# Pair choice in two halves, look-ups at 16 points of a node tile, and a test of rising destinations in a graph and product-key kernel

## The chip, the cores and the metric

The kernel runs on one core of a Trainium2 chip. The metric is the device time of one execution in microseconds. All data are float32; indices are int32.

## What is computed

A graph layer and then a product-key memory layer, each added to its input. There are 1250 nodes of width 512 and 21250 edges, sorted by destination. Cut to what matters, with the mish activation m * tanh(softplus(m)):

```python
xn = layernorm(x)
h = mish(concat([xn[src], xn[dst], edge_attr]) @ W1 + b1)      # per edge, 1088 -> 512
agg = segment_sum(mish(h @ W2 + b2), dst, 1250)
u = mish(concat([xn, agg]) @ W3 + b3)
x = x + layernorm(xn + u @ W4 + b4) * gamma + beta
xf = layernorm(x)
q = (xf @ Wq + bq).reshape(-1, 8, 128)                         # 8 heads
s1t, i1 = top_k(q[..., :64] @ keys[:, 0].T, 8)                 # of 256 keys
s2t, i2 = top_k(q[..., 64:] @ keys[:, 1].T, 8)
scores, best = top_k(s1t[..., :, None] + s2t[..., None, :], 8) # 8 of 64 pairs
idx = i1 * 256 + i2                                            # of the best pairs
vals = relu(xf . w_down[idx]) * softmax(scores)
x = x + sum(vals * w_up[idx])                                  # 64 pairs per node
```

Every node so needs 64 rows of `w_down` and 64 of `w_up`. The two tables lie side by side as `w_du`, so one row of a gather is 1024 numbers, 4 KB.

## The kernel before

The nodes are padded to 1280 and cut into NT = 10 tiles of R = 128 rows, the edges into ET = 170 tiles of 128, of which tile t holds the edges t, 170 + t, 340 + t and so on. Within a tile the destinations are therefore 170 places apart in the sorted list. Each engine has its own program in each block; the order of the work on it is written out by hand, and semaphores join the engines.

**First block (0 to some 100 us).** For each node tile VectorE computes the statistics (`stats`, `normal`), TensorE transposes (`turn`) and multiplies with two parts of W1, ScalarE and VectorE copy the two results (`keep_p`, `keep_q`), SyncE stores them as the tables P and Q (`store`). GpSimd (POOL) fills the two sums `agg` with zeros. Beside that `doubles(t)` on VectorE looks for repeated destinations in each edge tile: 17 comparisons of 128x128 per node tile (L297) against a row of destinations that SyncE spreads to all partitions (`load_row`, L168). It also writes `sidx`, the scatter indices with repeats sent to a dummy row. The counts are added (L322), summed over the partitions by a product (L355), and the result chooses between two forms of the edge block.

**Second block (to some 960 us).** `edges(True)` where no tile has a repeat, else `edges(False)`, which adds rows of equal destination with a product first. Per edge tile: two gathers, two matrix products, two activations and a scatter that adds.

**Last block (from some 973 us).** For node tile t, `run_tiles` runs a function `tile` on every engine: t = 0 and 1 written out, 2 to 7 in a loop, 8 and 9 written out. Node tile t's 64 pairs are consumed while the look-ups for tile t+1 (`look`) and the graph layer's node part for tile t+2 (`node`) are made in between. The steps are placed by a head counter h from 0 to 7, with eight pairs j in each:

- POOL: waits for the indices of the tile (`f_idx`), then gathers pair j into ring slot j % 24 (L746) once the product of the slot's last user is done (`f_pe`). The slots start anew with each tile, so pair j of 0 to 15 waits for pair 48 + j of the tile before.
- VectorE: for each pair one multiply with sum (L1009) over the gathered row. In h = 1 to 4 it looks up two heads after the eight pairs (`look_up_head`, L932 and L936: best 8 of 256 twice), after h = 5 `finish` (L952 to L976) chooses 8 of 64 pair sums for all heads, makes the indices (L970) and the probabilities. `NODE_PARTS` places a part of the node work after each h, `output(t-1)` (L986) adds tile t-1's result after h = 1.
- ScalarE: for each pair a diagonal matrix of the value (L869), up to eight ahead of the product. Ahead of the pairs of h: `look_up_head` (L796, copies queries and adds the bias), `keep_xf` at h = 2, `keep_x2` at h = 4, node parts, `exps` at h = 6. `keep_x2(t+1)` (L810) copies into the slot of `xr` from which tile t-1 was stored, and waits for that store (`f_out`).
- TensorE: for each pair one product of the diagonal with the gathered `w_up` rows, summed in PSUM (L1137). Ahead of the pairs of h = 1 to 4 it makes `queries` (L1081) for two heads and then `scores` (L1093) for the same two. `transposed`, `node_Tx`, `node_T`, `node_w3x` and `node_w3` stand at h = 1, `node_T2` and `node_w4` at h = 4.
- SyncE: loads for tile t+2, then the store of tile t-1 (L717), which waits for `output`.

Of the kernel before, what the change touches and what calls it, by code (L numbers as in the profile page):

```python
# [5 lines left out]
def gnn_peer_kernel(nc, x, src_cols, dst_cols, dst_row, ea_t, W1, b1, W2, b2, W3, b3, W4, b4,  # L6
# [32 lines left out]
    DSLOTS = 8  # L39
    RING = 24  # L40
# [3 lines left out]
    with ctx:  # L44
# [40 lines left out]
        cnt = sb("cnt", [R, ET])  # L85
# [49 lines left out]
        rows0, at = carve(at, 128, 2, CPT * R)  # L135
        rows0 = rows0.bitcast(i32)
# [3 lines left out]
        dc, at = carve(at, R, CPT)  # L140
        dd, at = carve(at, R, CPT)
        mm, at = carve(at, R, CPT)
        hit, at = carve(at, R, 4, R)
# [11 lines left out]
        with nc.Block() as block:  # L155

            @block.sync
            def _(sp):
# [7 lines left out]
                def load_row(t):  # L166
                    need(sp, n_dup, (t - 1) * CPT)
                    sp.dma_start(rows0[:, t % 2, :],  # L168
                                 dst_row[0:1, t * (CPT * R):(t + 1) * (CPT * R)]
                                 .to_broadcast([128, CPT * R])).then_inc(n_row[t % 2], 16)  # L170

# [13 lines left out]
                load_row(0)  # L185
                for t in range(3, NT):
                    load_x(t)
                load_row(1)
                for t in range(NT):
                    store(t)  # L190
                    if t + 2 < NT:
                        load_row(t + 2)
# [73 lines left out]
            def _(dve):  # L266
# [22 lines left out]
                def doubles(t):  # L289

                    dve.wait_ge(n_sx, t + 1)
                    dve.tensor_copy(dc[:, :], dstf[:, t * CPT:(t + 1) * CPT]).then_inc(n_dc, 1)
                    dve.wait_ge(n_dc, t + 1)
                    dve.wait_ge(n_row[t % 2], 16 * (t // 2 + 1))
                    for k in range(CPT):
                        need(dve, n_dup, t * CPT + k - 3)
                        dve.scalar_tensor_tensor(  # L297
                            hit[:, k % 4, :], rows0[0:R, t % 2, k * R:(k + 1) * R], dc[:, k:k + 1],
                            before[0:R, 0:R], ALU.is_equal, ALU.mult,
                            accum_out=cnt[:, t * CPT + k:t * CPT + k + 1]).then_inc(n_dup, 1)  # L300
                    dve.tensor_scalar(dd[:, :], dc[:, :], -1.0, dummy[:, 0:1], ALU.mult, ALU.add).then_inc(n_dd, 1)
                    dve.wait_ge(n_dup, (t + 1) * CPT)
# [26 lines left out]
            def _(pe):  # L329
# [10 lines left out]
                for t in range(NT):  # L340
                    if t + 1 < NT:
                        turn(t + 1)
# [268 lines left out]
        with nc.If(two_of_a_node == 0):  # L611
            edges(True)
# [571 lines left out]
```

## Time and profile before

| what | value |
|---|---|
| median of 3 runs | 2003.71 us (2001.88 to 2009.07) |
| the profiled execution | 2004.14 us |
| its span, first to last instruction | 2002.4 us |
| mean granted TensorE clock | 0.963 of full speed |
| busy: TensorE / VectorE / ScalarE / POOL | 89% / 74% / 55% / 68% |
| HBM read / written | 465.94 MB / 60.76 MB |

The span is the time between the first and the last instruction that the profiler saw; 1.7 us of the execution lie around it. A TensorE that counts as busy is not at its peak, since the ends of matmuls are modelled, and a few matmul records can be missing. The DMA share is the mean over the core's 16 DMA engines. One float32 product of 128x128 by 128x512 shows as two records.

### The profile page before, as it was taken

What the parts mean: (1) busy time and instruction counts of PE and PEld (TensorE: products, weight loads), DVE (VectorE), ACT (ScalarE), POOL (GpSimd) and SP (SyncE); (2) the same over time, 40 slices, a digit from 0 to 9 for tenths busy, and PEclk for the clock granted to TensorE, in tenths of its full rate; (3) what the DMA queues carried; (4) which work ended last, traced back from release to release, by engine and by line L of the source; (5) the groups of instructions that cost most, each with busy time, mean ns of one, the idle gap of its engine ahead of it and who ended that gap; (6) DMA issues with size and microseconds to landing.
All of it is one profiled execution on the core that took longest, in us unless ns stands there. A gap on an engine that the chain in (4) does not pass through costs nothing.

```text
span 2002.4 us, 27124 instructions
## 1 busy us (share of the span) xinstructions
PE 1780.3 (89%) x5262; PEld 817.4 (41%) x5262; DVE 1489.4 (74%) x3846; ACT 1099.6 (55%) x1779; POOL 1360.4 (68%) x1186
## 2 busy tenths in 40 slices
PE   7868999999999999999479899989798979898887
PEld 3323444444444444444144454535353534354322
DVE  6865878888878888877166878777868786878865
ACT  1166999999999999999222333333233332333332
POOL 2065888888888888886117577767675767676775
PEclk9988999999999999999799999999899999999999
DMA  9786888888888888886219799989897999798998
GB/s 339 285 281 135 172 167 170 171 166 169 172 167 169 172 166 169 172 167 125 50 51 399 287 407 353 408 327 409 332 406 293 404 340 403 300 400 326 390 387 337
DMA packets 177610, 527.82 MB, mean 264 GB/s; under 512 B 22142, under 2 KB 33278, under 8 KB 176096
## 3 DMA queue, kind: packets, MB, share of 16 engines
q0 software_dynamic: 145600, 475.08, 76.4%
q1 hardware_dynamic: 29488, 47.25, 6.7%
q10 hardware_dynamic: 2416, 4.46, 0.6%
q14 instruction: 86, 0.70, 0.1%
q8 instruction: 20, 0.33, 0.1%
HBM read 465.94 MB, written 60.76 MB: 263 GB/s over the span
## 4 chain that ended last, share of the span: by engine, by line
PE 28%; DVE 9%; issue 7%; DMA 3%; POOL 2%; ACT 2%; DVEq 0%; POOLq 0%; ACTq 0%; SPq 0%
PE bank L1137 15%; PE bank L1034 4%; PE bank L1081 4%; PE bank L1093 4%; DMA wide<-in_w_du,w 2%; POOL wide L746 2%; DVE wide L1009 2%; PE bank L1028 1%; DVE wide L910 1%; DVE w L961 1%; DVE wide L968 1%; DVE wide L966 1%; DVE w L969 1%; DVE w L956 1%; DMA wide<-agg_d 1%
## 5 line engine op out<-in xcount | busy, mean ns | idle before, releaser
L746 POOL DMA_INDIRECT wide<-in_w_du,w x620 | 657.5, 1060 | 343.3 <-issue 143.4
L1137 PE MATMUL bank<-wide 128*128 128x512 f32 x1240 | 585.4, 621 | 85.9 <-ACT wide L869 81.8
L604 PE MATMUL bank<-w,wide 128*128 128x512 f32 x1360 | 622.0, 600 | 0.0
L1009 DVE SCALAR_TENSOR_TENSOR wide<-wide,w 128x512 f32<-128x512 f32 x620 | 435.9, 751 | 101.5 <-DMA wide<-in_w_du,w 90.4
L1137 PEld LDWEIGHTS bank<-wide 128*128 128x128 f32 x1240 | 234.9, 197 | 424.4 <-issue 218.0
L869 ACT ACTIVATE wide<-ident,w 128x128 f32<-128x128 f32 x640 | 232.8, 398 | 317.4 <-DVE wide L1009 305.6
L604 PEld LDWEIGHTS bank<-w,wide 128*128 128x128 f32 x1360 | 245.8, 191 | 308.6 <-issue 308.3
L464 POOL DMA_INDIRECT agg_d<-wide x170 | 289.6, 1704 | 67.8 <-issue 27.2
L450 POOL DMA_INDIRECT wide<-P_d,wide x170 | 204.8, 1205 | 136.6 <-DVE wide L536 85.8
L561 DVE SCALAR_TENSOR_TENSOR wide<-wide 128x1024 f32<-128x1024 f32 (+1 forms) x174 | 209.1, 1202 | 63.0 <-ACT wide L494 62.8
L491 ACT ACTIVATE wide<-wide 128x1024 f32<-128x1024 f32 (+1 forms) x174 | 179.4, 1031 | 97.7 <-DVE wide L522 89.6
L450 POOL DMA_INDIRECT wide<-Q_d,wide x170 | 173.8, 1022 | 52.0 <-issue 52.0
L522 DVE TENSOR_TENSOR wide<-bank,b 128x512 f32<-128x512 f32 x170 | 116.9, 688 | 104.8 <-PE bank L604 104.8
L494 ACT ACTIVATE wide<-wide,ln 128x1024 f32<-128x1024 f32 (+1 forms) x174 | 194.3, 1117 | 0.0
L500 ACT ACTIVATE wide<-wide 128x1024 f32<-128x1024 f32 (+1 forms) x174 | 178.0, 1023 | 2.6 <-DVE wide L550 2.6
L483 ACT ACTIVATE wide<-wide 128x1024 f32<-128x1024 f32 (+1 forms) x174 | 178.7, 1027 | 0.1
L796 ACT ACTIVATE wide<-bank,bqc 128x128 f32<-128x128 f32 x80 | 29.4, 367 | 254.4 <-PE bank L1081 254.4
L581 PE MATMUL bank<-ident,wide 128*128 128x128 f32 x680 | 107.6, 281 | 47.7 <-DVE wide L561 27.3
L581 PEld LDWEIGHTS bank<-ident,wide 128*128 128x128 f32 x680 | 78.5, 142 | 164.3 <-DVE wide L561 67.5
L550 DVE TENSOR_SCALAR wide<-wide 128x1024 f32<-128x1024 f32 (+1 forms) x174 | 121.9, 701 | 5.0 <-ACT wide L491 4.9
L531 DVE TENSOR_TENSOR wide<-wide 128x512 f32<-128x512 f32 x170 | 120.6, 710 | 5.9
L529 DVE TENSOR_TENSOR wide<-bank,wide 128x512 f32<-128x512 f32 x170 | 115.9, 682 | 8.5 <-DMA wide<-Q_d,wide 8.2
(113 smaller groups left out, 1575.9 us busy)
## 6 DMA issues: line engine op xcount, KB each, us to landing
wide<-in_dst_row SPq DMA_DIRECT2D x10, 1088.0 KB, 10.0
wide<-in_w_du,w POOLq DMA_INDIRECT x620, 7.1
agg_d<-wide POOLq DMA_DIRECT2D x22, 256.0 KB, 18.9
wide<-in_ea_t SPq DMA_DIRECT2D x85, 64.0 KB, 3.4
wide<-in_x SPq DMA_DIRECT2D x20, 256.0 KB, 7.8
wide<-agg_d SPq DMA_DIRECT2D x20, 256.0 KB, 8.5
w1a<-in_W SPq DMA_DIRECT2D x4, 1024.0 KB, 11.5
wide<-P_d,wide POOLq DMA_INDIRECT x170, 4.4
```

The costliest lines, as they stand in the source:

```text
L450: pool.indirect_dma_start(out=G[:, k, m, :], out_offset=None, in_=table, in_offset=bass.IndirectOffsetOnAxis(ap=gix[:, m, k:k + 1], axis=0 ...
L464: pool.indirect_dma_start(out=agg_d[t % 2], out_offset=bass.IndirectOffsetOnAxis(ap=six[:, k:k + 1], axis=0), in_=H[:, k, D:2 * D] if plai ...
L483: act.activation(v, v, ACT.Ln, bias=1.0).then_inc(e_ln, 1)
L491: act.activation(U[:, p % 2, lo:hi], X[:, p % 4, lo:hi], ACT.Exp).then_inc(e_u, 1)
L494: act.activation(v, v, ACT.Exp, bias=ln2[0:R, :], scale=-1.0).then_inc(e_r, 1)
L561: dve.scalar_tensor_tensor(H[:, p % HS, lo:hi], V[:, p % 2, lo:hi], 1.0, X[:, p % 4, lo:hi], ALU.subtract, ALU.mult, reverse0=True).then_i ...
L581: last = pe.transpose(Tb[t % 2][:, 128 * k:128 * k + R], H[:, t % HS, 128 * k:128 * (k + 1)], ident[0:R, 0:R])
L604: last = pe.matmul(Wb[t % 2][0:R, :], hT[:, t % 2, k, 0:R], w2[:, k, :], start=(k == 0), stop=(k == KC - 1))
L746: pool.indirect_dma_start(out=ring[k], out_offset=None, in_=w_du, in_offset=bass.IndirectOffsetOnAxis(ap=idx[:, s, j:j + 1], axis=0), boun ...
L869: act.activation(dg[:, j % DSLOTS, 0:R], ident[0:R, 0:R], ACT.Relu, scale=inner[:, s, j:j + 1]).then_inc(f_dg, 1)
L1009: dve.scalar_tensor_tensor(junk[:, j % 2, :], ring[j % RING][:, 0:D], prob[:, s, h, k:k + 1], xc[:, s, :], ALU.mult, ALU.mult, accum_out=i ...
L1137: pe.matmul(banks[s][0:R, :], dg[:, j % DSLOTS, 0:R], ring[j % RING][:, D:2 * D], start=(j == 0), stop=(j == PICKS - 1)).then_inc(f_pe, 1)
```

## The change

1. **First block.** `doubles`, `load_row` and their buffers go. Instead a third small load brings the destinations shifted by one partition, and VectorE compares neighbouring partitions in four instructions (`rising`). The product over the partitions moves to node tile 1 and the result to a PSUM bank of tile 2. If all destinations rise from partition to partition there is no repeat, and `edges(True)` takes its scatter indices from `dsti`. Else a new block `resolve` does what `doubles` did, ahead of `edges(False)`.
2. **Last block, placement.** The head counter gives way to 16 points g with four pairs each. A head is looked up at each of the points 1, 2, 4, 5, 8, 9, 10, 11, and on TensorE its `scores` follow its own `queries`. The node parts are placed anew on all engines.
3. **Last block, `finish` in two halves** of four heads, after points 6 and 12, with `exps` in two halves at points 7 and 13. POOL waits for the first half of the indices ahead of pair 0 and for the second ahead of pair 32. Ahead of the loop the first half is made after head 3.
4. **`output` and `keep_x2`.** `output(t-1)` stands after point 3 (pair 15), `keep_x2(t+1)` ahead of the pairs of point 3.
5. **The last tile's gathers** fetch 112 rows instead of 128 (98 are used).

```diff
+    LAST_ROWS = -(-(OUT - (NT - 1) * R) // 16) * 16
...
-                load_row(0)
+                sp.dma_start(dstn[0:R - 1, :], dst_cols[1:R, :]).then_inc(c_idx, 16)
...
+                def rising():
+                    dve.wait_ge(c_idx, 48)
+                    dve.tensor_copy(dstf[:, :], dsti[:, :]).then_inc(n_sx, 1)
+                    dve.tensor_copy(dnf[0:R - 1, :], dstn[0:R - 1, :]).then_inc(n_sx, 1)
+                    dve.wait_ge(n_sx, 2)
+                    dve.tensor_tensor(falls[0:R - 1, :], dstf[0:R - 1, :], dnf[0:R - 1, :], ALU.is_ge).then_inc(n_sx, 1)
+                    dve.wait_ge(n_sx, 3)
+                    dve.tensor_reduce(cnts[0:R - 1, :], falls[0:R - 1, :], AX, ALU.add).then_inc(n_cs, 1)
...
-                    doubles(t)
...
                     keep_q(t)
+                    if t == 0:
+                        dve.wait_ge(n_any, 1)
+                        dve.tensor_scalar(shared[:, :], pq_bank(2, 1)[0:1, 0:1], 1.0, None, ALU.min).then_inc(n_sh, 1)
...
+                            goal = dsti if plain else sidx
+                            dve.tensor_copy(six[:, k:k + 2], goal[:, bass.ds(t + 4 * i, 2)]).then_inc(e_sci, 1)
...
+        HH = HEADS // 2
+        GROUP = 4
+        GROUPS = PICKS // GROUP
+        LOOK_AT = (1, 2, 4, 5, 8, 9, 10, 11)
...
-                    wait_alone(pool, f_idx, t + 1)
                     for j in range(PICKS):
                         k = j % RING
+                        if j % (PICKS // 2) == 0:
+                            wait_alone(pool, f_idx, 2 * t + 1 + j // (PICKS // 2))
...
+                        n = R if look else LAST_ROWS
...
+                    for g in range(GROUPS):
+                        if look and g == 0:
                             transposed(t + 1)
+                        if node and g == 1:
                             node_first(t + 2)
+                        if node and g == 8:
+                            node_h(t + 2)
+                        if look and g in LOOK_AT:
+                            look_up_head(t + 1, LOOK_AT.index(g))
+                        if look and g == 2:
                             keep_xf(t + 1, 1 - s)
+                        if look and g == 3:
                             keep_x2(t + 1, 1 - s, i + s)
...
+                        if look and g in (7, 13):
+                            exps(t + 1, int(g == 13))
...
+                NODE_AT = {0: node_sum, 4: node_x, 5: node_clamp, 7: node_mish, 10: node_y, 13: node_x2, 14: node_xf}
...
                 for h in range(HEADS):
                     look_up_head(0, h)
-                    if h == 4:
+                    if h == HH - 1:
+                        finish(0, 0, 0)
                         node_sum(1)
-                finish(0, 0)
+                finish(0, 0, 1)
...
+                        if look and g in LOOK_AT:
+                            look_up_head(t + 1, LOOK_AT.index(g))
+                        if node and g in NODE_AT:
+                            NODE_AT[g](t + 2)
+                        if g == 3 and (not static(t) or t > 0):
                             output(t - 1, 1 - s)
+                        if look and g in (6, 12):
+                            finish(t + 1, 1 - s, int(g == 12))
...
+                        if look and g in LOOK_AT:
+                            queries(t + 1, LOOK_AT.index(g))
+                        if node and g == 2:
                             node_w3x(t + 2)
+                        if look and g in LOOK_AT:
+                            scores(t + 1, LOOK_AT.index(g))
+                        if node and g == 3:
                             node_w3(t + 2)
+                        if node and g == 9:
                             node_w4(t + 2)
```

## Rows read from the trace of the kernel before

**Rows 1.** The page's part 2: GB/s in 40 slices of 50 us
```profile
GB/s 339 285 281 135 172 167 170 171 166 169 172 167 169 172 166 169 172 167 125 50 51 399 287 407 353 408 327 409 332 406 293 404 340 403 300 400 326 390 387 337
```

**Rows 2.** Timeline of POOL: start, us, engine line op out<-in [idle before <-releaser]
```profile
1322.93 1.33 POOL L746 DMA_INDIRECT wide<-in_w_du,w  x1 [0.31 <-issue]
1332.02 1.46 POOL L746 DMA_INDIRECT wide<-in_w_du,w  x1 [7.76 <-PE bank L1137]
...
1427.46 1.45 POOL L746 DMA_INDIRECT wide<-in_w_du,w  x1 [7.77 <-PE bank L1137]
```

**Rows 3.** Timeline of TensorE in one node tile of the loop
```profile
1277.47 1.95 PE L1081 MATMUL bank<-wide,wq 128*128 128x128 f32 x16
1279.35 2.37 PE L1093 MATMUL bank<-keys,wide 64*128 64x256 f32 x8
...
1304.92 3.70 PE L1034 MATMUL bank<-w1a,wide 128*128 128x512 f32 x8
1308.46 13.04 PE L1137 MATMUL bank<-wide 128*128 128x512 f32 x30
...
1329.07 16.27 PE L1137 MATMUL bank<-wide 128*128 128x512 f32 x32 [6.71 <-ACT wide L869]
```

**Rows 4.** Timeline of VectorE in the same tile: a look-up, and finish
```profile
1280.96 0.77 DVE L932 MAX8 w<-bank 128x8 f32<-128x256 f32 x2 [1.84 <-PE bank L1093]
...
1282.43 0.75 DVE L932 MAX8 w<-bank 128x8 f32<-128x256 f32 x2
...
1317.00 0.31 DVE L952 CAST w<-w 128x128 f32<-128x128 uint32 x1
...
1317.98 1.11 DVE L956 MAX8 w<-w 128x8 f32<-128x64 f32 x8 [0.15 <-DVE w L953]
...
1327.82 0.75 DVE L1009 SCALAR_TENSOR_TENSOR wide<-wide,w 128x512 f32<-128x512 f32 x1
```

**Rows 5.** Timeline of ScalarE in the same tile: a copy of queries, a diagonal
```profile
1279.54 0.37 ACT L796 ACTIVATE wide<-bank,bqc 128x128 f32<-128x128 f32 x1 [0.53 <-PE bank L1081]
...
1328.61 0.40 ACT L869 ACTIVATE wide<-ident,w 128x128 f32<-128x128 f32 x1 [8.86 <-DVE wide L1009]
```

**Rows 6.** Window of 2 us: PE, PEld, DVE, ACT, POOL busy, granted clock, DMA, GB/s
```profile
1330.00:1332.00 2.00, 2.00 (x4) 0.88 (x3) 2.00 (x7) 1.19 (x4) 0.00 (x0) 0.50 0.00 0
```

**Rows 7.** The addition of tile t-1, its store, and all stores' time to landing
```profile
1271.51 0.68 DVE L986 TENSOR_TENSOR wide<-bank,wide 128x512 f32<-128x512 f32 x1
...
1272.38 0.37 SPq L717 DMA_DIRECT2D out<-wide  x1
...
DMA to landing us min/median/max: 5.6/6.0/6.0
```

**Rows 8.** Groups by line: busy us, mean ns of one, of 512 and 64 elements
```profile
L966 DVE TENSOR_TENSOR wide<-w,iota 128x512 f32<-128x512 uint32 x20 | 13.9, 693 | 2.0
...
L959 DVE TENSOR_TENSOR w<-w 128x64 f32<-128x64 f32 x10 | 2.3, 235 | 1.0
```

**Rows 9.** TensorE: first product of tile 0, products behind finish in tiles 0, 8
```profile
1064.64 1.55 PE L1137 MATMUL bank<-wide 128*128 128x512 f32 x3 [2.17 <-ACT wide L869]
...
1142.25 8.81 PE L1137 MATMUL bank<-wide 128*128 128x512 f32 x16 [4.75 <-ACT wide L869]
...
1899.31 21.08 PE L1137 MATMUL bank<-wide 128*128 128x512 f32 x43 [9.04 <-ACT wide L869]
```

**Rows 10.** Timeline of POOL: the last gather of the kernel
```profile
1990.13 1.00 POOL L746 DMA_INDIRECT wide<-in_w_du,w  x1 [0.31 <-issue]
```

**Rows 11.** First block: TensorE products of two node tiles, its test, the last store
```profile
24.29 7.03 PE L350 MATMUL bank<-w1a,wide 128*128 128x512 f32 x16
...
31.60 7.03 PE L350 MATMUL bank<-w1a,wide 128*128 128x512 f32 x16
...
98.17 0.58 PE L355 MATMUL bank<-cnts,ones 128*128 128x1 f32 x2 [4.20 <-DVE cnts L322]
...
98.74 0.32 SPq L176 DMA_DIRECT2D P_d<-wide  x1
```

More of the change, by code:

```diff
@@ L134, in gnn_peer_kernel @@
         zero, at = carve(at, R, D)
-        rows0, at = carve(at, 128, 2, CPT * R)
-        rows0 = rows0.bitcast(i32)
+        dnf, at = carve(at, R, ET)
+        falls, at = carve(at, R, ET)
         st, at = carve(at, R, 2, 6)
@@ L342, in _ @@
                         turn(t + 1)
+                    if t == 1:
+                        pe.wait_ge(n_cs, 1)
+                        pe.matmul(pq_bank(2, 1)[:, 0:1], ones[0:R - 1, :], cnts[0:R - 1, :],
+                                  start=True, stop=True).then_inc(n_any, 1)
+                    if t == 2:
+                        pe.wait_ge(n_sh, 1)
                     pe.wait_ge(n_xt, t + 1)
@@ L352, in _ @@
                     last.then_inc(n_mm, 1)
-                pe.wait_ge(n_cs, 1)
-                pe.wait_ge(n_xt, NT)
-                pe.matmul(banks[0][:, 0:1], ones[:, :], cnts[:, :], start=True, stop=True).then_inc(n_any, 1)
         LAG = 4
@@ L612, in gnn_peer_kernel @@
+        not_rising = nc.values_load(shared[:, :], min_val=0, max_val=1)
+        with nc.If(not_rising == 0):
             edges(True)
         with nc.Else():
+            resolve()
             edges(False)
@@ L835, in _ @@
                         keep_x2(0, 0, 0)
+                        exps(0, 0)
                 node_first(1)
-                exps(0)
+                exps(0, 1)
                 node_rest(1)
@@ L949, in link @@
                         ins.then_inc(f_fin, 1)
[L950 to L955 removed]
+                        wait_alone(dve, f_fin, q * FIN + n[0])
@@ L956, in finish @@
+                    dve.wait_ge(f_top, tq * HEADS + (part + 1) * HH)
+                    dve.tensor_copy(topf[:, hs], topi[:, hs])
+                    link(dve.tensor_tensor(comb4[:, hs], top[:, hs, 0, :].unsqueeze(3).to_broadcast(H3),
+                                           top[:, hs, 1, :].unsqueeze(2).to_broadcast(H3), ALU.add))
+                    for h in heads:
                         last = dve.max(out=best[:, h, :], in_=comb[:, 64 * h:64 * (h + 1)])
                     last.then_inc(f_m2, 1)
-                    wait_alone(dve, f_m2, tq + 1)
@@ L959, in finish @@
-                    link(dve.tensor_tensor(ex, best, best[:, :, 0:1].to_broadcast([R, HEADS, TOPK]), ALU.subtract))
-                    for h in range(HEADS):
+                    wait_alone(dve, f_m2, q + 1)
+                    link(dve.tensor_tensor(ex[:, hs], best[:, hs], best[:, hs, 0:1].to_broadcast([R, HH, TOPK]),
+                                           ALU.subtract))
+                    for h in heads:
                         last = dve.max_index(pos[:, h, :], best[:, h, :], comb[:, 64 * h:64 * (h + 1)])
```

196 lines of the change are left out of this document (86 added, 110 removed).

## Prediction

> **What bounds the kernel now.** I read the page's GB/s line first, then the timelines of POOL, TensorE, VectorE and ScalarE over one node tile of the last stage, then the windows of the clock. The last half of the span is that stage: ten node tiles of 64 gathers of 512 KB. The rate swings between some 409 and some 326 GB/s with a period of one tile [rows 1]: full for most of a tile, then a hole. POOL shows the hole: a gather every 1.31 us, once per tile nothing for 7.8 us, and 95.4 us from one first gather to the next [rows 2]. The gather that ends the hole waits for a ring slot, which the product of pair 48 frees, and that product waits for `finish`, which holds VectorE for 10.8 us [rows 4] and leaves TensorE idle for 6.7 [rows 3].
>
> So it looks like a DMA bound with a hole. But TensorE has hardly any room of its own. Its work of a tile by [rows 3]: 64 products at 0.86 us (30 records, 13.04 us) are 55; eight heads of queries (0.94) and scores (1.15) are 16.7; three node products of 3.53 (1304.92 to 1308.46) are 10.6; four sets of transposes, some 0.45 each, 1.8. That is **84 us**. Add the 6.7 idle and about 1.8 for the low clock behind it (granted 0.50 at 1330 to 1332 [rows 6], the next 3.6 us or so at 1.2 instead of 2.4 GHz), and only some 3 us of 95.4 are waits for gathers. DMA or POOL alone would need 64 x 1.31 to 1.37 = 84 to 87 us. Both chains are nearly equal, so the question is what the new order adds to TensorE's idle time.
>
> **The rules of the walk** (all from rows of before). P, a product: 0.86. Q: 0.94; S: 1.15; W: 3.53. A look-up starts 1.6 us after its scores (1279.35 to 1280.96) and takes 1.47 (to 1282.43). VectorE does a pair in 0.67 (its 0.75 overlap); from a pair's start (1327.82) the diagonal starts 0.79 later and the product 1.25 later [rows 3 to 5]. In before, queries of two heads stand together, so ScalarE's copy of the first hides behind the second. Now a head's scores follow its own queries: the copy starts 0.19 after, lasts 0.37, plus 0.06: **0.62 bare per head**, except head 1, where the node's W stands between.
>
> **Half a finish.** Seven of its operations have 512 elements; at 256 each takes 0.43 instead of 0.69 (line between 64 and 512 elements [rows 8]): -1.8. The eight maxima (1.11 us) and eight index searches halve: -1.4. Small ones -0.2. So 10.8 - 3.4 = **7.4 us per half**, bounds 5.4 (exact half) and 8.5. VectorE pays 4 us more per tile; its own total stays near 79, below TensorE's.
>
> **A new wait.** `keep_x2(t+1)` overwrites a slot of `xr` and waits until the store of tile t-1 has landed. `output(t-1)` stays behind pair 15. The copy moves from ahead of pair 32 to ahead of **pair 12**. Queued behind it on ScalarE are the diagonals 12 to 15, for which TensorE waits; SyncE has only that store to issue. Landing takes 5.6 to 6.0 us, issue 0.87 after the addition starts [rows 7]. I take 6.0; it is this very transfer. Its other bound is a wait fully hidden.
>
> **Walk of one tile of the loop**, from scores of head 1 (us, TensorE):
> - To point 4: VectorE 1.6 + 1.47 + four pairs 2.7 + addition and issue 0.9 = 6.7, landing 12.7, copy and diagonal 1.0: product 12 at 13.7. TensorE is ready at 1.15 + 3.44 + 3.53 = 8.1, so it waits 5.6. Then 3.44 + 1.8 for the clock: 18.9.
> - Points 4, 5 to scores of head 3: Q, 0.62, S, 4P, Q, 0.62 = 7.7: 26.6.
> - Scores 3 to product 28 runs over VectorE: 1.6 + 1.47 + 0.3 + 2.7 + 7.4 + 1.25 = 14.7, where TensorE has 8.0 of work: idle 6.7. Then 3.44 + 1.8 + transposes 0.43: 47.0.
> - Points 8 to 11: 3 x (Q, 0.62, S, 4P) 18.45 + W 3.53 + Q, 0.62 = 23.5: 70.5.
> - Scores 7 to product 52 the same way, VectorE 0.5 late from `node_y`: 15.0, idle 6.9: 85.5. Four pairs (2.7) and `node_x2` (five operations of 512 elements and a small one, 3.6 by [rows 8]) set product 56: 6.3, then eight products 6.9: 98.7.
> - Transposes 1.5, 8P 6.9, 2Q, 0.62, S, W to the next scores 1: 15.5. **114.2 us** against 95.4.
>
> The gathers don't limit this: pair j's gather is freed by product j-24 (at the seam j-16), at least 16 pairs ahead, and 64 x 1.31 fits in 114.
>
> **The sum**, against the profiled 2004.1 (span 2002.4 and 1.7 around it; the median of the runs is 2003.7, so nothing is corrected):
> - First stage: 170 comparisons leave VectorE and ten row loads of 1.1 MB leave DMA. The test's product waits for them till 98.2 and the last stores are issued at 98.7. Without them TensorE runs tiles 1 to 9 at their own 7.3 us each from 24.3 [rows 11] and ends near 90, stores at 91: **-8**, bounds -10 (first loads sooner too) and -3 (other waits in between stay). What is late next is the last store itself. The new load of 127 rows holds up VectorE, but TensorE needs nothing more from it until 24.
> - Start of the last stage: the first indices come 12 us earlier, worth nothing, since VectorE is busy with node tile 1 until the first product at 1064.6 [rows 9]; the extra instructions and one low clock: **+3** (0 to 6).
> - Tile 0, first product to the product behind the finish: 77.6 before [rows 9]; the walk without the store wait (15.5 + 85.5 - 7.4) 93.6: **+16**.
> - From there to the same product of tile 8: 757.1 before [rows 9]. Now 7 x 114.2 + 105.5 (tile 8 has no node work: -8.7) = 904.9: **+147.8**.
> - To the end: 103.1 before. Now gather 4 of the last tile is issued 3 us after product 52, 59 more at 1.31 are 77.3, and from the last issue to the end it is 12.3 [rows 10]: 92.6, **-10.5**.
> - 112 rows instead of 128: a call on POOL takes 1.00 of the 1.31 [rows 10]. If it goes by rows, 64 x 0.125 = 8 less, if it is fixed, 0; no row decides, I take **-4**.
> Together +144.3: 2004.1 + 144.3 = **2148 us**.
>
> By the Trainium skill (DMA: Bandwidth & Descriptors, "Why a DMA increments its semaphore by 16 and not by 1") a load of 127 partitions goes through one of the 16 DMA engines, one of 112 through all. That would speak against the new load; no row of before shows such a one, and it would matter only if it landed behind 24 us, at most some 5 us of the first term.
>
> **Rivals.**
> - *A, the store wait is hidden* (slower still). Per tile 5.6 + 1.8 less: 106.8; over eight tiles -59: **2089**. For it: the copy never waited in before. Against: there it stood 20 pairs behind the addition, now 3 pairs ahead of it.
> - *B, the gathers stay the bound* (faster). The half indices come before the ring needs them, the hole closes, and a tile takes 87.4: 8 x 87.4 = 699 instead of 757, tile 0 unchanged, the other terms -19.5: **1927**. For it: the full rate in seven tenths of each tile [rows 1]. It needs TensorE's idle time per tile to fall from 8.5 to 3; against it stands that VectorE's lead at a look-up falls from eight pairs to four while two blocks of 7.4 replace one of 10.8. The point where it turns: about 97 us per tile is no change; below is faster. The Trainium skill (Perfetto Trace Analysis, "Optimizing Scalar/DVE Operations") says that breaking up instructions may finish work sooner where they cause bubbles on other engines; by that, B.
> - *C, about no change*: the 0.62 and store waits hidden and finish at its lower bound, near 97 to 98 per tile: 2005.
> - *D, the test finds no rise* and the slower edge path runs with the comparisons ahead of it: at least 50 us above, 2200. The edges are sorted and lie 170 apart in neighbouring partitions, and a node has far fewer than 170, so it passes.
>
> **How the numbers follow.** Forecast 0.60, A 0.22, B 0.12, C 0.04, D 0.02. Range: from the forecast's case with finish 5.4, no low clock behind the waits, and A at once, down to 2060; up with finish 8.5 and two more us per tile in waits, 2190. That holds the forecast's case and A, 8 in 10. About 0.5% is what a measurement of this kernel can tell from no change: faster 0.12, same 0.04, slower 0.84.
>
> **What the profile of after would show.** First gathers of successive tiles 114 us apart, DMA near 0.75 busy without a hole on POOL of one piece; two TensorE idles of 6 to 7 us per tile released by the diagonals behind `finish`; one of 5 to 6 where ScalarE's line of `keep_x2` waits for a DMA of SyncE; idle of 0.6 ahead of each head's scores. If the copy shows no idle ahead of it, A holds. If VectorE waits mainly for gathers and TensorE's idle per tile is under 10 us, the walk is wrong and B holds. The first stage must end near 91 to 95, and POOL's calls of the last tile tell whether 112 rows cost less.

## The result and the profile after

The kernel after takes **2205.6 us** (median of 4 runs, 2203.6 to 2211.9) against 2002.8 for the kernel before on the same chip (2001.4 to 2009.1): a ratio of 1.101, 95% interval 1.098 to 1.104. The forecast was 2148 us with a range of 2060 to 2190: the direction was right, the size was not, and the time lies above the range. The profiled execution took 2211.9 us with a span of 2210.1, so the step-by-step comparison below is made against it and the 2004.1 of the profiled execution before: +207.8 where the sum said +144.3. The executions of each kernel below lie within some 1% of each other, but for a single one of 10346 us, of the kernel after with its loop written out, which moves neither that kernel's median nor its ratio.

The page's GB/s line of after, in 40 slices of 55 us; [rows 1] is the same line of before:

```profile
GB/s 301 124 252 164 167 172 167 169 171 168 170 168 170 169 167 173 127 49 202 283 220 389 227 393 223 364 245 338 267 278 325 253 328 226 382 193 393 232 252 219
```

From slice 22 on the rate swings deeper than before (some 390 down to 195 GB/s), and, which I had not expected, the last two slices show 252 and 219 where before had 387 and 337. There the last tile is at work alone and should have run at the full rate.

The costliest lines of the last stage in the page's part 5: busy us, mean ns | idle time ahead, and what ended most of it:

```profile
L774 POOL DMA_INDIRECT wide<-in_w_du,w x620 | 652.1, 1052 | 540.6 <-PE bank L1174 316.5
L1174 PE MATMUL bank<-wide 128*128 128x512 f32 x1240 | 642.8, 662 | 194.2 <-ACT wide L898 194.1
...
L961 DVE MAX8 w<-bank 128x8 f32<-128x256 f32 x160 | 61.1, 423 | 335.5 <-PE bank L1129 335.5
```

VectorE stands 335 us ahead of its look-ups and waits for TensorE's scores; TensorE stands 194 ahead of its products and waits for diagonals: behind `finish` on VectorE, behind a wait for a store on ScalarE, and in the last tile for the gathers. So VectorE and TensorE wait for each other in turn.

TensorE's timeline over one tile of the loop, to be held against [rows 3] (a product of 128x512 shows as two records, so x8 are four products):

```profile
1454.70 5.40 PE L1174 MATMUL bank<-wide 128*128 128x512 f32 x8 [5.12 <-ACT wide L898]
...
1489.85 3.60 PE L1174 MATMUL bank<-wide 128*128 128x512 f32 x8
1499.46 5.25 PE L1174 MATMUL bank<-wide 128*128 128x512 f32 x8 [6.02 <-ACT wide L898]
1505.87 7.13 PE L1174 MATMUL bank<-wide 128*128 128x512 f32 x16 [1.16 <-ACT wide L898]
1512.84 0.60 PE L1064 MATMUL bank<-ident,wide 128*128 128x128 f32 x4
1516.91 6.76 PE L1174 MATMUL bank<-wide 128*128 128x512 f32 x8 [3.46 <-ACT wide L898]
...
1525.97 1.45 PE L1129 MATMUL bank<-keys,wide 64*128 64x256 f32 x4 [0.54 <-ACT wide L824]
1527.35 3.70 PE L1174 MATMUL bank<-wide 128*128 128x512 f32 x8
...
1535.31 1.45 PE L1129 MATMUL bank<-keys,wide 64*128 64x256 f32 x4
...
1548.78 6.19 PE L1174 MATMUL bank<-wide 128*128 128x512 f32 x8 [4.95 <-ACT wide L898]
...
1556.40 1.45 PE L1129 MATMUL bank<-keys,wide 64*128 64x256 f32 x4 [0.54 <-ACT wide L824]
```

Here is the walk of the forecast, step for step. The stop behind the first `finish` is 5.12 (said: 6.7), that behind the second 6.02 (6.9), that of the store wait 4.95 (5.6), the one ahead of a head's scores 0.54 (0.62); from scores of head 1 to product 12 it is 1535.31 to 1548.78, 13.5 (13.7). Four products behind one of these stops take 5.25 to 6.19 instead of 3.60, at the low clock. A head's scores take 1.38 (1525.97 to 1527.35), where the walk had 1.15. One stop was not in the walk: 3.46 at 1516.91, with four products of 6.76 behind it. That is the loop's edge (below). The clock behind it, in a window of the same columns as [rows 6]:

```profile
1517.00:1523.00 6.00, 6.00 (x7) 2.42 (x8) 4.54 (x13) 1.21 (x3) 4.48 (x6) 0.50 1.02 404
```

The additions of one tile's result (the kernel's `output`), one per tile, show how long a tile takes. The middle one here comes after a jump back of the loop:

```profile
1418.85 0.69 DVE L1021 TENSOR_TENSOR wide<-bank,wide 128x512 f32<-128x512 f32 x1
...
1541.07 0.69 DVE L1021 TENSOR_TENSOR wide<-bank,wide 128x512 f32<-128x512 f32 x1
...
1658.94 0.69 DVE L1021 TENSOR_TENSOR wide<-bank,wide 128x512 f32<-128x512 f32 x1
```

Over the jump it is 122.2 us from one to the next, without a jump 117.9.

ScalarE's copy `keep_x2` in that tile, and the waits from 1200 to 2000 us (line waited for, us in total, times, longest):

```profile
1547.80 0.63 ACT L838 ACTIVATE wide<-wide 128x512 f32<-128x512 f32 x1 [13.69 <-DMA out<-wide]
```

```profile
DVE w L961 <- PE bank L1129: 253.0, 47, 13.6
...
PE bank L1174 <- ACT wide L898: 125.9, 38, 6.2
POOL wide L774 <- issue: 106.1, 310, 6.1
ACT wide L838 <- DMA out<-wide: 81.7, 6, 13.9
```

The store was issued at 1541.94 and the copy started 5.9 us later, when it had landed; the copy waits for it in every tile of the loop.

The first block and the first product of the last stage, against the last lines of [rows 11] and the first of [rows 9]:

```profile
89.60 0.32 SPq L167 DMA_DIRECT2D P_d<-wide  x1
```

```profile
1059.26 3.70 PE L1174 MATMUL bank<-wide 128*128 128x512 f32 x8 [0.98 <-ACT wide L898]
```

The last but one store is issued at 89.6 instead of 98.7, and the first product comes 5.4 us earlier. (The new load of 127 rows held VectorE up for 3.9 us near 17.7, and no product of TensorE came later for it.)

And the last tile: its products, and a window of 10 us (PE, PEld, DVE, ACT, POOL busy, granted clock, DMA share, GB/s); the second fence is a window of before's last tile:

```profile
2086.61 21.77 PE L1174 MATMUL bank<-wide 128*128 128x512 f32 x46 [4.43 <-ACT wide L898]
...
2137.41 1.13 PE L1174 MATMUL bank<-wide 128*128 128x512 f32 x2 [0.65 <-ACT wide L898]
2139.24 1.12 PE L1174 MATMUL bank<-wide 128*128 128x512 f32 x2 [0.71 <-ACT wide L898]
...
2130.00:2140.00 10.00, 6.38 (x12) 1.78 (x12) 4.04 (x11) 2.03 (x6) 7.77 (x8) 1.00 1.03 251
```

```profile
1940.00:1950.00 10.00, 8.70 (x16) 2.38 (x16) 6.07 (x16) 3.11 (x8) 7.56 (x9) 1.00 1.03 409
```

The products are 1.84 us apart; in before a pair takes 1.28. The DMA engines are busy all the time in both windows (1.03), but move 251 GB/s instead of 409. POOL still issues most gathers 1.30 us apart and runs ahead, and a gather lands 25.9 us after its issue. So here a gather of 112 rows is not cheaper: its rows take longer.

**Where the 207.8 us come from**, by the terms of the sum (said / was):

| term | said | was | read from |
|---|---|---|---|
| first block and start of the last stage | -5 | -5.4 | 1064.64 to 1059.26 |
| tile 0, first product to behind `finish` | +16 | +14.8 | 92.4 against 77.6 |
| from there to the same product of tile 8 | +147.8 | +177.8 | 1151.66 to 2086.61: 934.95 against 757.1 |
| to the end, with the 112 rows | -14.5 | +20.4 | 123.5 against 103.1 |

Two terms failed: the tiles of the loop by 30 us, the last tile by 35.

### The profile page after: what moved, and what is told of

Read it like the earlier page. It is cut to its first block, busy times and chain, and to the rows that moved or that the text cites. A ratio compares the mean times of both kernels' runs of the same rounds, so it can differ in the third digit from the quotient of the medians.

```text
span 2210.1 us, 27058 instructions
## 1 busy us (share of the span) xinstructions
PE 1853.1 (84%) x5262; PEld 840.1 (38%) x5262; DVE 1451.6 (66%) x3618; ACT 1092.5 (49%) x1789; POOL 1355.3 (61%) x1186
## 4 chain that ended last, share of the span: by engine, by line
PE 30%; DVE 11%; issue 6%; DMA 6%; ACT 2%; DVEq 0%; POOL 0%; ACTq 0%; POOLq 0%; SPq 0%
PE bank L1174 18%; PE bank L1129 4%; PE bank L1070 4%; DMA wide<-in_w_du,w 4%; PE bank L1117 3%; DVE wide L1045 2%; DMA out<-wide 2%; ACT wide L824 1%; PE bank L1064 1%; DVE w L995 1%; DVE wide L1000 1%; DVE wide L1002 1%; DVE w L1003 1%; DVE w L965 1%; ACT wide L898 1%
## 5 line engine op out<-in xcount | busy, mean ns | idle before, releaser
L1174 PE MATMUL bank<-wide 128*128 128x512 f32 x1240 | 642.8, 662 | 194.2 <-ACT wide L898 194.1
L1174 PEld LDWEIGHTS bank<-wide 128*128 128x128 f32 x1240 | 245.7, 209 | 550.1 <-ACT wide L898 320.1
L898 ACT ACTIVATE wide<-ident,w 128x128 f32<-128x128 f32 x640 | 226.8, 395 | 267.8 <-DVE wide L1045 264.6
L961 DVE MAX8 w<-bank 128x8 f32<-128x256 f32 x160 | 61.1, 423 | 335.5 <-PE bank L1129 335.5
L1129 PE MATMUL bank<-keys,wide 64*128 64x256 f32 x320 | 112.4, 435 | 42.1 <-ACT wide L824 33.6
```

What stands on the lines that cost most here:

```text
L898: act.activation(dg[:, j % DSLOTS, 0:R], ident[0:R, 0:R], ACT.Relu, scale=inner[:, s, j:j + 1]).then_inc(f_dg, 1)
L1129: pe.matmul(s_bank[h % 2][0:R, NKEYS * a:NKEYS * (a + 1)], qh[half, h % 2, 0:R], keys[half, NKEYS * h:NKEYS * (h + 1)], start=True, stop=T ...
L1174: pe.matmul(banks[s][0:R, :], dg[:, j % DSLOTS, 0:R], ring[j % RING][:, D:2 * D], start=(j == 0), stop=(j == PICKS - 1)).then_inc(f_pe, 1)
```

## The experiments

All ratios are to the kernel before on the same chip, with 95% intervals. The kernel after stands at 1.101.

### The rows of a gather

```diff
-    LAST_ROWS = -(-(OUT - (NT - 1) * R) // 16) * 16
+    LAST_ROWS = R
```

> The kernel after, with the last tile's gathers fetching 128 rows again. Theory: a gather of 112 rows is slower, not faster. In the last tile of after the products come 1.84 us apart where before had 1.28 per pair, so 60 pairs x 0.56 = 34 us go back: 2206 - 34 = 2172 us, and the products of the last tile come some 1.3 us apart. Rival: the pace of the last tile comes from something else (the ring's order, a low clock, the end of the halves), and the rows are worth nothing or the few us that the forecast gave them: 2206 to 2210.

Measured 2183.4 us, ratio 1.089 (1.087 to 1.092). The same edit the other way round, on the kernel before:

```diff
+                        n = R if look else LAST_ROWS
-                            out=ring[k], out_offset=None, in_=w_du,
-                            in_offset=bass.IndirectOffsetOnAxis(ap=idx[:, s, j:j + 1], axis=0),
+                            out=ring[k][0:n, :], out_offset=None, in_=w_du,
+                            in_offset=bass.IndirectOffsetOnAxis(ap=idx[0:n, s, j:j + 1], axis=0),
```

> The kernel before, with one change: the gathers of its last tile fetch 112 rows. Theory: the same 34 us are lost with no other part of the change there, 2003 + 33 = 2036 us. Rival: the slow pace needs the new order around it, and here 112 rows give 1999 to 2004.

Measured 2030.6 us, ratio 1.013 (1.011 to 1.015), 26 us more than before. So 112 rows cost 22 to 26 us with either order around them; the theory holds, its size of 34 was a third to a half too large. The profile of the first one, with 128 rows, shows the last tile at 400 GB/s in the packets of the window 2130 to 2170; behind it the same window of after:

```profile
DMA packets 4400, 16.05 MB, mean 401 GB/s; under 512 B 486, under 2 KB 486, under 8 KB 4399
...
wide<-in_w_du,w POOLq DMA_INDIRECT x31, 6.7
```

```profile
DMA packets 2772, 9.95 MB, mean 249 GB/s; under 512 B 347, under 2 KB 347, under 8 KB 2771
...
wide<-in_w_du,w POOLq DMA_INDIRECT x28, 25.9
```

16 engines, 40 us: 0.145 us of an engine for a packet with 128 rows, 0.231 with 112. Is 112 a special number? The last tile with eight counts of rows, one after the other, for eight pairs each:

```diff
-                        n = R if look else LAST_ROWS
+                        n = R if look else (128, 120, 112, 104, 96, 64, 128, 112)[j // 8]
```

> The kernel after, with the gathers of the last tile fetching 128, 120, 112, 104, 96, 64, 128 and 112 rows for eight pairs each (groups under 98 rows leave out rows of the output). In after, 112 rows keep the DMA engines busy all the time at 250 GB/s: 0.23 us of an engine for a row of 4 KB against 0.145 with 128 rows. Theory: only 128 rows get the short time per row; 120, 104 and 96 rows show 1.5 to 1.9 us per pair, and 64 rows no less than POOL's 1.31. Rival: the loss belongs to 112 alone (its split over the engines), and 120, 104 and 96 rows run at POOL's 1.31.

One execution, 2208.3 us; the groups under 98 rows leave out rows of the output, so only its pace is read. VectorE's pairs, each released by its gather. Two of each of the groups of 120, 96, 64, 128 and 112 rows:

```profile
2106.31 0.75 DVE L1045 SCALAR_TENSOR_TENSOR wide<-wide,w 128x512 f32<-128x512 f32 x1 [1.36 <-DMA wide<-in_w_du,w]
2108.50 0.75 DVE L1045 SCALAR_TENSOR_TENSOR wide<-wide,w 128x512 f32<-128x512 f32 x1 [1.44 <-DMA wide<-in_w_du,w]
...
2155.32 0.75 DVE L1045 SCALAR_TENSOR_TENSOR wide<-wide,w 128x512 f32<-128x512 f32 x1 [0.81 <-DMA wide<-in_w_du,w]
2156.88 0.75 DVE L1045 SCALAR_TENSOR_TENSOR wide<-wide,w 128x512 f32<-128x512 f32 x1 [0.79 <-DMA wide<-in_w_du,w]
...
2167.61 0.75 DVE L1045 SCALAR_TENSOR_TENSOR wide<-wide,w 128x512 f32<-128x512 f32 x1 [0.54 <-DMA wide<-in_w_du,w]
2168.91 0.75 DVE L1045 SCALAR_TENSOR_TENSOR wide<-wide,w 128x512 f32<-128x512 f32 x1 [0.53 <-DMA wide<-in_w_du,w]
...
2179.41 0.75 DVE L1045 SCALAR_TENSOR_TENSOR wide<-wide,w 128x512 f32<-128x512 f32 x1 [0.52 <-DMA wide<-in_w_du,w]
2180.70 0.75 DVE L1045 SCALAR_TENSOR_TENSOR wide<-wide,w 128x512 f32<-128x512 f32 x1 [0.52 <-DMA wide<-in_w_du,w]
...
2191.46 0.75 DVE L1045 SCALAR_TENSOR_TENSOR wide<-wide,w 128x512 f32<-128x512 f32 x1 [1.19 <-DMA wide<-in_w_du,w]
2193.41 0.75 DVE L1045 SCALAR_TENSOR_TENSOR wide<-wide,w 128x512 f32<-128x512 f32 x1 [1.19 <-DMA wide<-in_w_du,w]
```

A pair every 2.17 us with 120 rows (the middle of the group), 1.95 with 112, some 1.9 with 104, 1.56 with 96, 1.29 with 64 and 1.29 with 128. Up to 2185 the DMA engines are busy all the time (share 1.03 to 1.04), and the gathers issued from 2155 to 2170 land 22.4 us after their issue. A full gather is as quick as one of half the rows, and of the counts between every one is slower, the nearest to 128 most of all. The rival (only 112) falls. By the Trainium skill (DMA: Bandwidth & Descriptors, "The descriptor swizzle") each of the 16 engines of a transfer of 1 MiB to 128 partitions writes eight partitions of one port. A guess from it is that a gather of fewer rows is divided in another way, with several engines on one port. No run here shows which port an engine wrote, so the reason stays open.

### The wait for the store

```diff
-                        if look and g == 3:
-                            keep_x2(t + 1, 1 - s, i + s)
...
                         if look and g in (7, 13):
                             exps(t + 1, int(g == 13))
+                        if look and g == 7:
+                            keep_x2(t + 1, 1 - s, i + s)
```

> The kernel after, with the copy of x2 (keep_x2) moved from ahead of pair 12 to ahead of pair 28, where the store has long landed. Theory: the wait for the store lies bare on TensorE, 5.6 us and 1.8 of low clock in each of eight tiles: 2206 - 59 = 2147 us. Rival: finish sets the pace there and takes most of it back, since VectorE is the later engine at product 28 in any case: 2190 to 2206.

Measured 2146.6 us, ratio 1.071 (1.068 to 1.073): 59 us less than after, as expected. The waits of its trace from 1200 to 2000 us name no DMA of `out` any more. Rival A of the forecast (the wait is hidden) falls with it.

### The bare copies

```diff
+                        if look and g == LOOK_AT[0]:
+                            queries(t + 1, 0)
-                        if look and g in LOOK_AT:
-                            queries(t + 1, LOOK_AT.index(g))
...
                         if look and g in LOOK_AT:
                             scores(t + 1, LOOK_AT.index(g))
+                            if g != LOOK_AT[-1]:
+                                queries(t + 1, LOOK_AT.index(g) + 1)
```

> The kernel after, with the queries of each next head issued directly behind the scores of the one before it, so that ScalarE's copy can run beside products. Theory: six copies of 0.62 lie bare per tile, and the queries of head 4 (0.94) move into the idle time behind the first finish: 4.7 us in each of eight tiles and 3.7 in tile 0, 2206 - 41 = 2165 us. Rival: ScalarE reaches the copy too late in any case, since four diagonals are queued ahead of it, and the scores wait as before: 2195 to 2206.

Measured 2169.9 us, ratio 1.081 (1.077 to 1.085), 36 less: the theory, within the interval.

### VectorE's lead at `finish`

```diff
+        DVE_AT = (2, 3, 5, 6, 9, 10, 11, 12)
...
-                        if look and g in LOOK_AT:
-                            look_up_head(t + 1, LOOK_AT.index(g))
+                        if look and g in DVE_AT:
+                            look_up_head(t + 1, DVE_AT.index(g))
```

> The kernel after, with each look-up of VectorE behind the next four pairs instead of ahead of them; TensorE's order and the places of finish are as before. Theory: VectorE's lead at finish is too short by the four pairs (2.7 us) that stand between the look-up and finish, and the addition ahead of the store comes 2.7 earlier too: three times 2.7 in each of eight tiles, some 2206 - 65 - 5 = 2136 us. Rival: VectorE can't do those pairs ahead, since their gathers are not there or ScalarE is behind: 2190 to 2206.

Measured 2147.4 us, ratio 1.072 (1.070 to 1.074): 58 less instead of 70. The stop behind the second half is shown here, on TensorE; it is 3.4 instead of 6.0:

```profile
1471.91 13.54 PE L1175 MATMUL bank<-wide 128*128 128x512 f32 x24 [3.40 <-ACT wide L899]
```

### One `finish` instead of two

`finish` and its signals as in the kernel before, placed behind pair 51 only:

```diff
-                        if look and g in (6, 12):
-                            finish(t + 1, 1 - s, int(g == 12))
+                        if look and g == 12:
+                            finish(t + 1, 1 - s)
```

> The kernel after, with finish of all eight heads in one piece behind pair 51, and one batch of indices per tile; look-ups still spread. Theory: what costs is the second stop of TensorE, not the size of a stop: the first idle of 6.7 and its low clock of 1.8 go, the second grows by 3.4: -5.1 in each of nine tiles, 2206 - 46 = 2160 us. Rival: the early half of the indices is worth something to the gathers, which come late without it, and the time stays or grows: 2206 to 2240.

Measured 2176.8 us, ratio 1.088 (1.084 to 1.091): 29 less, not 46. The sign is the theory's. The long stop came out as expected (9.65 us on TensorE at 1486.03, by the forecast's terms 6.9 + 3.4 = 10.3), but the stop that went had been only 5.1 and not 6.7.

### The four repairs at once, and the loop written out

The four edits of the runs with 128 rows, the late copy, the queries ahead and the later look-ups, in one kernel:

> The kernel after with four repairs at once: 128 rows, keep_x2 ahead of pair 28, queries one head ahead, look-ups four pairs later; finish in two halves stays. Theory: the waits lie on TensorE's chain one behind the other, so the gains add up: 22 + 59 + 36 + 58 = 175, 2205 - 175 = 2030 us, a tile of the loop near 98 us, still above before because two stops of finish remain. Rival 1: they overlap, and a third is lost, 2080 to 2100. Rival 2: with the waits gone the early half of the indices pays at last, and the time falls under that of before: below 1990.

Measured **2030.0 us**, ratio 1.013 (1.011 to 1.014). The four gains as measured one by one (22, 59, 36 and 58 us) add up with nothing lost. What was slow in after is accounted for by these four, save 26 us over before. TensorE's two stops in a tile of it:

```profile
1507.19 5.40 PE L1177 MATMUL bank<-wide 128*128 128x512 f32 x8 [2.44 <-ACT wide L899]
...
1546.99 13.55 PE L1177 MATMUL bank<-wide 128*128 128x512 f32 x24 [3.36 <-ACT wide L899]
```

The term of the tiles was 30 us short of what was measured. The stop at 1516.91 pointed to the loop's edge, where VectorE stands for no reason that the trace shows:

```profile
1515.47 0.75 DVE L1045 SCALAR_TENSOR_TENSOR wide<-wide,w 128x512 f32<-128x512 f32 x1 [4.92 <-issue]
```

```diff
-            with eng.Fori(1, NT // 2 - 1) as i:
+            for i in range(1, NT // 2 - 1):
                 tile(0, i, True, True)
                 tile(1, i, True, True)
```

> The kernel after with the loop over the six middle tiles written out, nothing else changed. At two places of the loop's edge VectorE and ScalarE stand for 4.9 us for no reason that the trace shows, TensorE 3.5 behind them, and the tile that ends there is 4 us longer. Theory: this is the price of the loop's jump, and it is part of the 3.6 us per tile by which the walk of the forecast was short: 2 or 3 edges of 4 to 5 us, 2206 - 12 = 2194 us. Rival: it is the fetching of instructions as such, which straight code has too: 2203 to 2210.

Measured 2164.1 us, ratio 1.079 (1.077 to 1.081): 41 less, three times the expected price of the jumps. The stands of 4.9 us are gone from its trace, and the tiles that were the loop's come 110.1 to 112.7 us apart, where the loop had 117.3 to 118.1 and, over its two jumps, 122. So the jumps cost some 4 us each; most of the gain lies inside the tiles. The same two operations of `finish` in after (first fence) and in straight code (second) show a part of it:

```profile
1493.95 0.43 DVE L1000 TENSOR_TENSOR wide<-w,iota 128x256 f32<-128x256 uint32 x1
1494.52 0.43 DVE L1002 TENSOR_TENSOR wide<-wide,w 128x256 f32<-128x256 f32 x1
```

```profile
1486.26 0.43 DVE L1000 TENSOR_TENSOR wide<-w,iota 128x256 f32<-128x256 uint32 x1
1486.72 0.42 DVE L1002 TENSOR_TENSOR wide<-wide,w 128x256 f32<-128x256 f32 x1
```

A dependent pair of operations starts 0.57 apart inside the loop and 0.46 outside, and half a `finish` takes 7.46 (1490.75 to 1498.21) against 6.10 (1483.55 to 1489.65), 2.7 us per tile for both halves. Inside the loop the value that a link waits for is held in a register, and `wait_alone` adds an increment; which of the two costs was not tried. The kernel before, written out the same way:

> The kernel before with its loop written out. Theory: a chained wait of VectorE costs 0.12 us more inside the loop; before has 11 such links on the bare path per tile where after has 22, and two or three edges of 5 us: six tiles x 1.4 + 12 = 20 us, 1984 us, half of the 41 that after got. Rival: the whole gain of 41 in after is of the loop alone and before gets it too, 1963 us; or before hides it behind its gathers, 2000 or more.

Measured 1980.9 us, ratio 0.989 (0.987 to 0.990), 22 less: half of 41. So the loop's price exists in both kernels, and the kernel with two halves pays about twice as much.

> The kernel after with the four repairs and the loop written out. Theory: the stops of 2.4 and 3.4 us shrink by 1.4 each and the edges go, 5 us per tile in six tiles: 2030 - 32 = 1998 us, a little above before written out (1984). Rival: with short stops the early half of the indices now pays, and it falls below before written out, under 1975.

Measured 2013.4 us, ratio 1.006 (1.004 to 1.009), 15 more than the theory had. The order of after, mended in all points and written out, stays behind before written out. Its runs spread from 2002 to 2019, so its size is less sure than the others'; none of them reaches the 1981 of before written out.

### What sets the pace of the kernel before

The theory says that TensorE's stops do. Then a later look-up should help there as well:

```diff
-                        if look and 1 <= h <= 4:
-                            look_up_head(t + 1, 2 * h - 2)
-                            look_up_head(t + 1, 2 * h - 1)
+                        if look and h in (1, 2, 3, 5):
+                            n = min(h, 4)
+                            look_up_head(t + 1, 2 * n - 2)
+                            look_up_head(t + 1, 2 * n - 1)
```

> The kernel before, with one change: VectorE looks up heads 6 and 7 behind pair 47 instead of ahead of pair 40, directly ahead of finish; TensorE's order is as it was. Theory: in before, too, TensorE's chain sets the pace, and the stop of 6.7 (with 1.8 of low clock) behind finish comes from VectorE's eight pairs (5.4) between scores and finish. They go ahead of it, and TensorE's stop shrinks to 1.3: 6 to 7 less in each of nine tiles, down to what POOL's 64 x 1.31 allows: some 1950 us. Rival: before is bound by the gathers with their hole, which the same batch of indices at the same product keeps: 1990 to 2004.

Measured 2029.9 us, ratio 1.013 (1.012 to 1.015): **slower**, against both expectations. Its trace tells why; VectorE's `node_y`, which stands ahead of pair 40, waits for a node product that TensorE makes only behind the scores, and TensorE later waits for VectorE:

```profile
1314.59 0.69 DVE L897 TENSOR_TENSOR wide<-bank,wide 128x512 f32<-128x512 f32 x1 [9.33 <-PE bank L1035]
```

```profile
1337.67 20.65 PE L1138 MATMUL bank<-wide 128*128 128x512 f32 x42 [9.44 <-ACT wide L869]
```

The look-ups had stood in that gap for nothing; without them it was empty, and they were paid for behind it. The first block of after with this same last stage:

> The first block of the kernel after and the last stage of the kernel before with heads 6 and 7 looked up behind pair 47. Theory: the gain of the first block (11 us, measured alone) and that of the later look-up add up, since they lie in different stages: some 1940 us. Rival: the start of the last stage takes it back, about the time of the later look-up alone.

Measured 2020.0 us, ratio 1.008 (1.007 to 1.009), 10 below the one without. So the first block's gain adds up, and the look-up's place was wrong. With `node_y` moved behind `finish` too (and ScalarE's `exps` ahead of `node_norm`):

```diff
-                        if node and h != 5:
+                        if node and h not in (4, 5):
                             NODE_PARTS[h](t + 2)
...
                         if look and h == 5:
                             finish(t + 1, 1 - s)
+                        if node and h == 5:
+                            node_y(t + 2)
```

> The kernel before with heads 6 and 7 looked up behind pair 47 and, other than in the run without it, node_y behind finish. VectorE does pairs 40 to 47 beside TensorE's scores and node product, so finish begins some 3 us after the scores are there instead of 8. Theory: TensorE's stops set the pace of before too; the stop of 6.7 us and its low clock go in nine tiles, 6 to 8 each, 2004 - 60 = 1944 us, and POOL's 64 x 1.31 becomes the bound. Rival: before is bound by its gathers, and their hole stays: 1985 to 2004.

Measured 1978.5 us, ratio 0.987 (0.986 to 0.989): 24 less, between the theory (60) and its rival. VectorE's pairs 42 to 47 ahead of the look-up show what takes the rest:

```profile
1298.59 0.75 DVE L1009 SCALAR_TENSOR_TENSOR wide<-wide,w 128x512 f32<-128x512 f32 x1 [0.52 <-DMA wide<-in_w_du,w]
1299.86 0.75 DVE L1009 SCALAR_TENSOR_TENSOR wide<-wide,w 128x512 f32<-128x512 f32 x1 [0.52 <-DMA wide<-in_w_du,w]
```

They come 1.28 us apart, at the pace of the gathers, and TensorE's stop only shrinks from 6.7 to 4.9. That fits what the forecast read in before: both chains are nearly equal.

The first block alone, with the last stage of before:

> The first block of the kernel after with the last stage of the kernel before (128 rows, one finish). Theory: the first part of the change is a gain that the last stage does not take back. The last store of the block is issued at 89.6 to 90.0 instead of 98.7, so 2003 - 9 = 1994 us. Rival: the later stages do not start earlier for it (the edge block waits for something else), 2002 to 2004.

Measured 1993.3 us, ratio 0.995 (0.993 to 0.997). The first part of the change is a gain of 11 us (10 beside the later look-ups).

### The best version, and what the halves are worth

> The first block of the kernel after, the last stage of before with the later look-up and node_y behind finish, loop written out. Theory: the parts add up as far as POOL allows (64 x 1.31 = 84 us per tile): 1944 - 11 - 15 = 1918 us. Rival: the gathers' hole remains and it stays over 1960.

Measured **1950.9 us**, ratio 0.974 (0.973 to 0.975): faster than both kernels, though 33 above the theory, as the gathers now set VectorE's pace ahead of `finish` (waits of 0.5 us for a DMA again, TensorE's stop 3.7).

> The kernel after with the four repairs and, beside them, finish in one piece behind pair 51 (the repaired kernel with halves took 2030 us). Theory: the halves buy nothing, as the gathers do not limit this order. Its stops of 2.4 and 3.4 us with a low clock behind each (2 x 1.8) become one of 3.4 + 3.4 = 6.8 with 1.8: 0.8 less in each of nine tiles, 2023 us. Rival: with the other waits gone the early half of the indices keeps the gathers ahead, and without it the time grows by 10 us or more, over 2040.

Measured 2041.9 us, ratio 1.018 (1.015 to 1.021): 12 us **more** than with halves; the theory falls here. TensorE's stop is 6.7 as it said, but POOL shows another wait; the largest one of POOL in a tile with the whole `finish`, and with halves:

```profile
1551.06 1.24 POOL L775 DMA_INDIRECT wide<-in_w_du,w  x1 [16.81 <-issue]
```

```profile
1541.93 1.00 POOL L775 DMA_INDIRECT wide<-in_w_du,w  x1 [9.28 <-PE bank L1177]
```

With the whole `finish` POOL waits 16.8 us, until the indices are made (VectorE writes them at 1549.79), and not for a ring slot. From 1100 us on, VectorE waits for gathers for 64.5 us in all, with halves for 39.0. That speaks for what rival B said of the halves, once the order around them leaves TensorE short stops; that the late gathers make up all of the 12 us is not shown. In after as it was the halves cost 29.

## Why the prediction was wrong in size

- *What bounds the kernel*: right. Stops on TensorE's chain set the time of after. (The rate that it read as swinging between 409 and 326 GB/s goes down to 287 in [rows 1].) The sizes were rougher: ahead of their runs the four repairs were priced at 34, 59, 41 and 70 us, and they gave 22, 59, 36 and 58, one by one and together.
- *Half a finish, 7.4*: measured 7.46. *0.62 bare per head*: 0.54, and 36 us by its run. *The new wait, 5.6*: 4.95, and 59 us by its run, the price that rival A had been given.
- *Walk of one tile, 114.2*: **missed**, 30 us over the eight tiles of its term. The additions come 117.8 us apart on average over the stretch of tile 1 to 8. Two things were short. First, the walk had nothing for the loop's edge, a stand of 4.9 us of VectorE and ScalarE at each jump back: the two tiles with a jump take 122 us, some 4 more than the others of the loop, 8 us in all. (Before has that edge too: VectorE stands 5.2 us at 1443.49 and TensorE 4.1.) Second, a tile of the loop without a jump takes 117.3 to 118.1, 3.6 more than said, 18 us over five tiles. In the one from 1294.97 to 1413.10 it is 6.8 instead of 5.7 from product 28 to the queries behind its four products, as the low clock holds on longer; from there to the scores of head 7 it is 24.8 instead of 23.5, since a head's scores alone take 1.38 and not 1.15, the half of two heads together in before; and from product 56 to the next tile's scores of head 1 it is 23.9 instead of 22.4, with a stop of 0.98 at the seam of two tiles that the walk put at nothing. The last 4 us lie outside the five loop tiles.
- *First stage -8, start of the last stage +3, tile 0 +16*: right within 1.3 us each (the two first together -5.4, and +14.8).
- *To the end -10.5*: near by the run with 128 rows, where product 52 of tile 8 stands at 2087.33 and the span ends at 2182.1: 94.8 against 92.6.
- *112 rows instead of 128, -4, bounds 0 and -8*: **missed, in sign**. It costs 22 to 26 us by the medians of two runs, and 28.7 between the two profiled executions. The step looked at POOL's call, which does not change (1.00 of 1.30 us with 112 rows too, as the second bound said), and never priced the transfer. The trace of before shows no smaller gather from `w_du`, and nothing in it excluded a loss; the bound had to reach into one, and the range with it.
- *The load of 127 rows*: no cost on the path; the trace shows VectorE's wait for it (3.9 us) and no later product. The views read here do not tell how many engines carried it.
- *Rival B and the Trainium skill's advice on splitting instructions* (Perfetto Trace Analysis, "Optimizing Scalar/DVE Operations"): splitting `finish` lost 29 us in this kernel and gained 12 in the one with the four repairs.

## What to carry to other kernels

Where work is spread over more points of a loop, count the hand-overs: each point gives the engine that waits a chance to be late, and a lead that stood eight items deep is now four. Price what such a split adds to each engine's *lead* at the places where the others wait, not its busy time, and put a copy that waits for a store well behind it. And an edit that "fetches less" needs a row that shows a smaller transfer being quicker: without one its bound reaches into a loss.

## What the runs showed of the hardware that was not expected

- A gather of rows of 4 KB to 128 partitions came every 1.28 us (0.145 us of a DMA engine per packet); of 120 rows every 2.17, of 112 every 1.7 to 1.95, of 96 every 1.56, of 64 every 1.29. With eight rows fewer than 128 the pace is at its worst, and only with 64 it is back.
- POOL's call of a gather took 1.00 us with 128 rows and 0.99 with 112.
- A chained pair of VectorE operations of 256 elements started 0.57 us apart in a loop whose waits hold register values, 0.46 in straight code; a whole `finish` took 10.8 and 9.5. Written out, the kernel before gained 22 us and the kernel after 41.
- At the edge of the loop VectorE and ScalarE stood for 4.9 us; in straight code they did not.
